# One copy before a transpose: from ScalarE to GpSimd, and its PSUM tile from p6 to p7

**Profiler page.** How to read it: one execution, slowest core, us unless ns; L and a number is a source line. 1 busy time by engine, 2 the same in 40 slices (tenths; PEclk the granted TensorE clock), 3 DMA queues, 4 the chain that set the end, 5 groups by cost and what they waited for, 6 DMA issues and landing times.

```text
span 5900.9 us, 63660 instructions; the slowest of 8 cores (5856.3 to 5900.9 us)
## 1 busy us (share of the span) xinstructions
PE 4897.2 (83%) x23008; PEld 2265.8 (38%) x23456; DVE 2010.1 (34%) x3760; ACT 659.8 (11%) x1547; POOL 342.1 (6%) x485
## 2 busy tenths in 40 slices
PE   6856777767766777751999999999999998999999
PEld 2323333333323333321444444444444443444444
DVE  2334444432344444334333333233333321222222
ACT  0011111110011111110111111111111110000000
POOL 0000000000000000000111111011111100000000
PEclk9978888888978888885999999999999998999999
DMA  4232110114232111022455565366666634444543
GB/s 66 36 88 61 52 51 29 34 31 70 46 81 61 52 43 36 27 66 85 115 137 135 129 138 134 73 138 138 135 138 135 136 67 156 148 148 130 161 136 100
DMA packets 368739, 551.70 MB, mean 93 GB/s; under 512 B 228784, under 2 KB 261808, under 8 KB 364464
## 3 DMA queue, kind: packets, MB, share of 16 engines
q0 software_dynamic: 241296, 303.17, 25.4%
q1 hardware_dynamic: 127136, 244.43, 12.0%
HBM read 480.53 MB, written 160.43 MB: 109 GB/s over the span
## 4 chain that ended last, share of the span: by engine, by line
PE 74%; DVE 11%; issue 6%; DMA 6%; ACT 2%; DVEq 1%; POOL 0%; another core or an unknown queue 0%; ACTq 0%; SPq 0%; POOLq 0%
PE p L811 8%; PE p L823 8%; PE p L809 8%; PE p L955 8%; PE p L821 7%; PE p L953 7%; PE p L536 5%; PE p L532 5%; PE p L396 3%; PE p L424 3%; DMA arena<-xT 2%; PE p L300 2%; PE p L302 2%; DMA arena<-gw 2%; PE p L324 2%
## 5 line engine op out<-in xcount | busy, mean ns | idle before, releaser
L811 PE MATMUL p<-arena 128*128 128x512 bf16 x2304 | 882.8, 383 | 9.3 <-DMA arena<-gw 4.0
L823 PE MATMUL p<-arena 128*128 128x512 bf16 x2304 | 873.2, 379 | 4.9
L809 PE MATMUL p<-arena 128*128 128x512 bf16 x2212 | 847.6, 383 | 28.2 <-DMA arena<-gw 27.4
L821 PE MATMUL p<-arena 128*128 128x512 bf16 x2211 | 838.0, 379 | 0.0
L955 PE MATMUL p<-arena 128*128 128x512 bf16 x2048 | 777.8, 380 | 4.3
L953 PE MATMUL p<-arena 128*128 128x512 bf16 x1967 | 747.2, 380 | 35.3 <-DMA arena<-sas 35.3
L848 DVE TENSOR_TENSOR arena<-arena,p 128x512 f32<-128x512 f32 x256 | 176.0, 687 | 1123.0 <-PE p L823 1123.0
L424 PE MATMUL p<-arena 128*128 128x512 bf16 (+3 forms) x2266 | 472.4, 363 | 31.5 <-DVE arena L402 18.1
L532 PE MATMUL p<-arena 128*128 128x512 bf16 x1001 | 424.0, 424 | 83.0 <-DVE arena L519 80.6
L536 PE MATMUL p<-arena 128*128 128x512 bf16 x1037 | 440.9, 425 | 30.0 <-DVE arena L519 19.7
L830 ACT ACTIVATE arena<-p 128x512 f32<-128x512 f32 x288 | 172.1, 598 | 1717.2 <-PE p L811 1717.2
(11 more groups left out here) (100 smaller groups left out, 4298.2 us busy)
## 6 DMA issues: line engine op xcount, KB each, us to landing
arena<-ws POOLq DMA_DIRECT2D x256, 512.0 KB, 5.2
hps<-arena SPq DMA_DIRECT2D x128, 512.0 KB, 2.7
arena<-hps POOLq DMA_DIRECT2D x16, 4096.0 KB, 24.3
arena<-xT POOLq DMA_DIRECT2D x32, 1024.0 KB, 8.5
arena<-x SPq DMA_DIRECT2D x64, 512.0 KB, 4.1
x1s<-arena SPq DMA_DIRECT2D x64, 512.0 KB, 2.9
arena<-x1s SPq DMA_DIRECT2D x64, 512.0 KB, 4.3
y<-arena SPq DMA_DIRECT2D x64, 512.0 KB, 2.9
```

Of the source, the lines that this page charges most:

```text
L809: inst = e.matmul(p[0][:, :], st, x1tr_sl(h, k, n0l, n0l + 512), start=(k == 0), stop=(k == KD - 1))
L811: inst = e.matmul(p[1][:, :], st, x1tr_sl(h, k, n0l + 512, n0l + 1024), start=(k == 0), stop=(k == KD - 1))
L821: inst = e.matmul(p[2][:, :], st, x1tr_sl(h, k, n0l, n0l + 512), start=(k == 0), stop=(k == KD - 1))
L823: inst = e.matmul(p[3][:, :], st, x1tr_sl(h, k, n0l + 512, n0l + 1024), start=(k == 0), stop=(k == KD - 1))
```

**Starting point.**

| | before |
|---|---|
| median of the timed runs | 5896.33 us (5886.78 to 5905.87) |
| profiled execution, its own time | 5902.42 us |
| its span, slowest of 8 cores | 5900.9 us |
| PE busy | 4897.2 us (83%) |
| DVE busy | 2010.1 us (34%) |
| ACT busy | 659.8 us (11%) |
| POOL busy | 342.1 us (6%) |
| PE busy from 700 to 1100 us (attention) | 299.97 of 400 us, granted clock 0.88 |
| PE busy from 3100 to 5900 us (experts) | 2711.82 of 2800 us, granted clock 0.99 |

**Reference program.**

```python
q = x @ WQ; k = x @ WK; v = x @ WV
scores = einsum('bsd,btd->bst', q, k) / sqrt(dk)      # causal mask
attention = softmax(scores, axis=-1)
x1 = layernorm(x + einsum('bst,btd->bsd', attention, v))
logits = x1 @ router_w.T + router_bias                # top 4 of 32, normalised
h = silu(x1 @ gate_w) * (x1 @ up_w)                   # every expert
out = sum over the 4 chosen of score * (h @ down_w) + shared expert
y = layernorm(x1 + out)
```

**Modification.** The cast of the normalised tile `x1tF` to bf16 goes from ScalarE to GpSimd, and the eight transposes after it write the PSUM tile p7 in place of p6; the copy out of PSUM reads p7. Nothing else is changed. The first group of transposes of P (`emit_tr(0)`) writes p6, the second p7, and so on in turn.

```diff
                     def emit2():
-                        B.op("act", lambda e: e.copy(out=x1tC[:, :], in_=x1tF[:, :]),
+                        B.op("pool", lambda e: e.tensor_copy(x1tC[:, :], x1tF[:, :]),
                              reads=[x1fB], writes=[x1cB])
 
                         def xtr(e):
                             inst = None
                             for k in range(KD):
                                 inst = e.transpose(
-                                    p6[:, k * 128:(k + 1) * 128],
+                                    p7[:, k * 128:(k + 1) * 128],
                                     x1tC[:, k * 128:(k + 1) * 128], idb[:, :])
                             return inst
-                        B.op("pe", xtr, reads=[x1cB, idbB], writes=[p6B])
-                        B.op("dve", lambda e: e.tensor_copy(x1TC[:, :], p6[:, :]),
-                             reads=[p6B], writes=[x1TB])
+                        B.op("pe", xtr, reads=[x1cB, idbB], writes=[p7B])
+                        B.op("dve", lambda e: e.tensor_copy(x1TC[:, :], p7[:, :]),
+                             reads=[p7B], writes=[x1TB])
```

**After the run.** Faster: a run takes 1.0% less time than it did.

The kernel after takes 5840.06 us against 5908.63 us for the kernel before: 0.9895 of the time, with a 95% interval of 0.9865 to 0.9925. The two times are medians of all executions and differ by 68.6 us; the ratio gives 62 us (44 to 80). 82 us were forecast, and the time is inside the forecast range.

What follows compares the result with a forecast made beforehand. The prediction took VectorE's queue (rescales, copies of x1 and P) to bound the attention tiles. Gains of 45, 29.1 and 8 us sum to 82 us, 5896 - 82 = 5814 us; it predicted 5815 us, between 5760 and 5880 us.

Steps and rivals of the forecast that it cites:

- At first sight 411 us can go, but behind both waits stands VectorE's queue.: Attention stage: TensorE's waits of 300.1 and 110.9 us cannot all go, since VectorE's rescales and copies still come first.
- The cast on GpSimd would be done well before TensorE asks: Attention tiles: without the softmax's exponentials ahead of it, the cast ends early and x1 transposes move into VectorE's rescale time.
- One group of transposes leaves the path in each longer tile: Between VectorE's two copies: one transpose group goes, 0.93 us per tile, 45 us over 48 tiles with at least two groups.
- the second group, taken to last as long as the copy of P: P transposes on p7: this group still waits for the x1 copy and takes about as long as the copy of P.
- In the short tiles 37 us go: Short tiles: VectorE's 29.1 us wait for x1 transposes goes, plus half a group in each of 16 tiles, 8 us.
- The fear that the cast would be several microseconds long and hold VectorE up: GpSimd cast: a hold of VectorE for about 2 us in 64 tiles costs 128 us against 82, ending near 5942 us.

**Why the prediction was right.**

The main cause of the gain is the PSUM tile. With the x1 transposes written to p7 and the cast left on ScalarE, the kernel took 0.9889 of the time before (0.9860 to 0.9917), the full change 0.9895 (0.9865 to 0.9925); with the cast moved to GpSimd and p6 kept, it took 0.9987 (0.9974 to 1.0001). The forecast was 82 us less; the ratio gives 62 us (44 to 80), the medians 68.6 us. As long as the x1 transposes used p6, the first group of P transposes, which also writes p6, could start only after VectorE had copied x1 out of it, and VectorE copied nothing before it had rescaled P. On p7 that group runs before VectorE has rescaled (in the tile looked at, even before it begins), and VectorE's copy of P follows its copy of x1 with no transposes between them.

- "At first sight 411 us can go, but behind both waits stands VectorE's queue." This was right and decided the size. The wait for the cast was 300.1 us in the profile before and 78.7 us after, while the wait of the P transposes for VectorE's copy of x1 rose from 110.9 to 271.7 us. With the rescales left out, the kernel after went from 5834.8 to 5708.5 us (one execution), and the stop in a long tile from 6.47 to 3.24 us: the rescales are about half of it, and the rest is the softmax's chain from the last scores to its correction factors, which the prediction did not name.
- The cast on GpSimd would be done well before TensorE asks. Right in the long tiles: it takes 1.04 us and was done 6.6 us ahead in the tile looked at. In 24 of the 64 tiles, the short ones and the last of each sequence, TensorE still waited for it, because there it has no scores left to do when the layer norm delivers the cast's input. The gain of the cast is in those: in the tiles 0, 1, 3, 4 and 5 of core 5 the x1 transposes began 3.1 to 4.5 us after the layer norm's end before, and 1.3 to 1.6 us after it with the cast on GpSimd.
- One group of transposes leaves the path in each longer tile, priced at 0.93 us. The gap between the last score product and the first product with V shrank by 36 us in the 32 longer tiles of core 5, 1.1 us per tile. In the tile looked at, VectorE's two copies started 2.06 us apart before and 0.60 us after, 1.46 us less, and part of that was lost again: the second group, taken to last as long as the copy of P (0.68 us), took 1.01 us at the lower clock.
- In the short tiles 37 us go, 29.1 us of them VectorE's wait for the late cast and its transposes. Of that wait 11.5 us stayed, so this term was too large. The total of the gaps fell by 92.5 us over all tiles (548.0 to 455.5 us) against the 82 us of the sum, so the terms together were about right. The split between the two parts of the change was not: with p7 alone the gaps fell by 69.7 us, 33.5 us of them in the first 14 tiles of each sequence, with the cast alone by 18.8 us.
- What the sum left out is TensorE's clock. The products with V that ran at half clock rose from 404 to 543 on core 5. A product at half clock starts 0.427 us after the one before it, at full clock 0.216 us, so 139 more of them cost 139 x 0.211 = 29 us. 92.5 - 29 = 63 us, beside the 68.5 us by which the first expert matmul came earlier in the mean of the eight cores; the 5 us left over are not traced to one place. The same sum gives 53 us for p7 alone, where that matmul came 65.4 us earlier, and 8 us for the cast alone, where it came 6.1 us earlier, so the account holds to some 12 us. That the forecast of 82 us landed 13 us off the medians is in part luck: two errors of opposite sign, 10 us too little gain in the gaps and 29 us of clock put at nothing, cancelled in part.

The clock is read from these groups of core 5, before and then after, with busy time and mean ns of one, then idle time before them and what ended it:

```profile
L532 PE MATMUL p<-arena 128*128 128x512 bf16 x1056 | 452.2, 428 | 96.5 <-DVE arena L519 93.5
L536 PE MATMUL p<-arena 128*128 128x512 bf16 x1056 | 448.1, 424 | 0.0
```

```profile
L532 PE MATMUL p<-arena 128*128 128x512 bf16 x1056 | 470.7, 446 | 117.0 <-DVE arena L519 116.7
L536 PE MATMUL p<-arena 128*128 128x512 bf16 x1056 | 465.2, 440 | 0.0
```

The same 2112 products take 16 to 18 ns more each on average. How that comes about shows in another long tile of core 5, before and then after:

```profile
1005.02 1.86 PE L509 MATMUL p<-idb,arena 128*128 128x128 bf16 x16 [2.51 <-DVE arena L609]
...
1007.78 0.54 PE L532 MATMUL p<-arena 128*128 128x512 bf16 x1
1008.16 0.38 PE L536 MATMUL p<-arena 128*128 128x512 bf16 x1
1008.38 0.38 PE L532 MATMUL p<-arena 128*128 128x512 bf16 x1
```

```profile
981.59 1.01 PE L509 MATMUL p<-idb,arena 128*128 128x128 bf16 x8 [6.01 <-DVE arena L609]
982.40 0.63 PE L532 MATMUL p<-arena 128*128 128x512 bf16 x1
982.83 0.63 PE L536 MATMUL p<-arena 128*128 128x512 bf16 x1
...
986.24 0.59 PE L536 MATMUL p<-arena 128*128 128x512 bf16 x1
986.66 0.38 PE L532 MATMUL p<-arena 128*128 128x512 bf16 x1
```

After the stop the products start 0.43 us apart, the level of 1.2 GHz, and later 0.22 us apart, the level of 2.4 GHz. In this tile three products were slow before and ten after. Before the change more of the time at the lower level passed in the transposes, whose mean fell from 285 to 252 ns (P) and from 295 to 234 ns (x1); now more of it falls on the products with V. This is so in the sum and not in every tile: in the tile with the stop of 6.47 us ten products were slow before and four after. That the idle wait is what makes products slow in the long tiles was shown by doing the x1 transposes ten times over in 36 of the tiles: with VectorE's queue unchanged, the slow products went from 543 to 352, and the kernel from 5834.8 to 5802.9 us (0.9817 of the time before, 0.9788 to 0.9845). Some 77 of the additional slow products stand in the first 14 tiles of each sequence, most of which this run left as they were; what raised the count there is not shown.

The Trainium skill ("TensorE: Matmul & The Clock Gate", section "Wait — 56ns, not 53.3ns?") gives start-to-start times of 426.7 and 215.7 ns for a matmul of 512 columns at the two levels; the rows above agree.

**What to carry to other kernels.**

A wait that the profile puts down to one instruction is worth only what the next wait behind it does not take over: here 300 us at the cast were worth about 8 us alone, not clear of zero (0.9974 to 1.0001), because VectorE's queue ended later in the long tiles. When two uses share a PSUM tile, look at which copy out of the tile the other use must wait for; here giving them different tiles alone brought 0.9889, as much as the whole change (0.9895). And when several short stops of TensorE become one longer stop, count the matmuls that follow at the lower clock before counting the saved wait as gain.

**What the runs showed of the hardware.**

Useless work made the kernel faster: 2592 more transposes, put into the wait for VectorE, took 32 us off (5834.8 to 5802.9 us). In the tile looked at TensorE then stood idle for 2.45 us in place of 6.47 us, and the products with V took 0.38 us from the first on, where they had started at 0.63 us. The granted clock of core 5 from 340 to 1240 us, as length, busy time of TensorE, granted clock and DMA, is this for the kernel after and then for that kernel:

```profile
340.00:1240.00 900.00, 662.29 (x3272) 0.87 0.19 51
```

```profile
340.00:1240.00 900.00, 721.15 (x4612) 0.92 0.20 52
```

GpSimd cast 128x1024 fp32 to bf16 in 1.04 us, where ScalarE took 1.03 us, and VectorE's maxima, one of which ran beside each of these casts in the long tiles, kept their mean of 646 ns (busy 186.0 us in both profiles). A span on GpSimd is rough in the profile, but the starts around it agree: in the last tile but one of a sequence, with no exponentials left, the x1 transposes began 1.44 us after the layer norm's end with the cast on ScalarE and 1.55 us with it on GpSimd. The fear that the cast would be several microseconds long and hold VectorE up had no ground in this kernel. The Trainium skill ("GPSIMD Engine Reference", section "4.1 Engine selection") calls GpSimd roughly line-rate for operations with one input; this cast agrees.
